# Issuing the two transfers of transposed row maxima from ScalarE's queue instead of SyncE's

**Profiler page.** One profiled execution on the slowest core, in us unless ns is written; L12 is line 12 of the kernel. 1 busy time (PEld: TensorE's weight loads), 2 busy tenths in 40 slices (PEclk: granted clock), 3 DMA queues, 4 the chain that ended last, 5 costly groups with the idle time before them and its releaser, 6 DMA issues. The chain is left out here.

```text
span 575.4 us, 12777 instructions
## 1 busy us (share of the span) xinstructions
PE 527.3 (92%) x4556; PEld 369.5 (64%) x4556; DVE 460.6 (80%) x1495; ACT 303.6 (53%) x607; POOL 186.4 (32%) x358
## 2 busy tenths in 40 slices
PE   1778799999999999999999999999989988999996
PEld 0567576666767567667666676744545777878884
DVE  6567879988988988998998888776754798779754
ACT  1421457676665766765767666664757033314040
POOL 6080123532322623232262232232644361333200
PEclk9988899999999999999999999976969999999999
DMA  8636562862853848538376495377944341404021
GB/s 289 223 103 89 70 75 49 157 97 57 111 77 56 109 123 107 80 59 110 59 94 89 65 116 76 58 106 233 315 141 171 85 157 30 146 9 151 15 74 73
DMA packets 48341, 61.96 MB, mean 108 GB/s; under 512 B 8820, under 2 KB 24500, under 8 KB 48278
## 3 DMA queue, kind: packets, MB, share of 16 engines
q1 hardware_dynamic: 47510, 60.35, 52.1%
q0 software_dynamic: 768, 0.79, 0.4%
HBM read 26.91 MB, written 8.66 MB: 62 GB/s over the span
## 5 line engine op out<-in xcount | busy, mean ns | idle before, releaser
L668 DVE CUSTOM_DVE_ANT_0 bank<-bank,tri 128x512 f32<-128x512 f32 (+3 forms) x512 | 240.9, 511 | 42.3 <-PE bank L394 39.0
L618 ACT ACTIVATE PR<-bank 128x512 f32<-128x512 f32 (+1 forms) x384 | 192.2, 528 | 75.8 <-PE bank L410 72.3
L782 POOL TENSOR_SCALAR_AFFINE_SELECT PR<-PR 128x256 f32<-128x256 f32 x256 | 98.2, 420 | 273.4 <-ACT PR L618 273.3
L394 PE MATMUL bank<-KS,QS 48*128 48x512 f32 (+3 forms) x512 | 143.6, 343 | 7.6 <-DVE MB L668 3.9
L410 PE MATMUL bank<-QS,KS 50*128 50x512 f32 (+3 forms) x512 | 139.6, 359 | 3.9 <-ACT PR L618 3.6
L471 PE MATMUL bank<-HT,WQ 64*128 64x512 f32 (+1 forms) x372 | 110.1, 405 | 1.6 <-DVE HT L1528 1.5
L471 PE MATMUL bank<-HT,WK 64*128 64x512 f32 (+1 forms) x372 | 109.3, 404 | 0.0
L394 PEld LDWEIGHTS bank<-KS,QS 48*128 48x128 f32 x512 | 88.7, 192 | 28.5 <-issue 11.8
L410 PEld LDWEIGHTS bank<-QS,KS 50*128 50x128 f32 x512 | 82.8, 192 | 18.2 <-ACT PR L618 13.0
L450 PE MATMUL bank<-PR,V 128*17 128x512 f32 (+3 forms) x1024 | 87.5, 463 | 0.0
L668 DVE DVE_READ_ACCUMULATOR2_ANT MB<- 128x1 f32 x512 | 71.2, 139 | 0.0
(11 more groups left out here) (130 smaller groups left out, 559.9 us busy)
## 6 DMA issues: line engine op xcount, KB each, us to landing
QS<-QE SPq DMA_DIRECT2D x90, 128.0 KB, 4.4
KS<-KE SPq DMA_DIRECT2D x90, 128.0 KB, 6.5
ao_dram<-AO SPq DMA_DIRECT2D x16, 256.0 KB, 3.5
wm_late<-in_wmod SPq DMA_DIRECT2D x8, 512.0 KB, 6.6
AON<-ao_dram SPq DMA_DIRECT2D x4, 1024.0 KB, 8.3
X<-in_x SPq DMA_DIRECT2D x16, 256.0 KB, 5.4
out<-T SPq DMA_DIRECT2D x16, 256.0 KB, 2.0
XH<-in_x SPq DMA_DIRECT2D x3, 1024.0 KB, 7.3
```

The source lines that it names most:

```text
L394: mm = nc.tensor.matmul(MX[ring_bank[entry]][:, off:off + n], QS[rows(h, 48), f, j, qb * 128:(qb + 1) * 128], KS[rows(h, 48), f, j, 0:n], ...
L618: nc.scalar.activation(PR[:, gi, 2 * h + jj, FILL_OFF[s]:FILL_OFF[s] + n], ST[h][:, 0:n], ACT.Exp, scale=HD ** -0.5).then_inc(s_ex[h], 1)
L668: last = nc.vector.tensor_tensor_reduce(out=bank_[:, off:off + n], in0=bank_[:, off:off + n], in1=tri[:, L - n:L], scale=1.0, scalar=NEG, ...
L782: last = nc.gpsimd.affine_select(out=part, in_=part, compare_op=ALU.is_ge, fill=0.0, base=0, pattern=[[0, 2], [1, 128]], channel_multiplie ...
```

**Old kernel.**

- median of 3 runs: 573.56 us
- profiled execution, its own time: 577.16 us
- its span: 575.4 us
- mean granted clock of TensorE: 0.958
- TensorE busy: 527.3 us (92%)
- VectorE busy: 460.6 us (80%)
- ScalarE busy: 303.6 us (53%)
- GpSimd busy: 186.4 us (32%)

**Task.**

```python
h = _layernorm(x) * (1 + ca) + sa
q, k, v = (h @ W.T + b, split in 32 heads of 16, for W in Wq, Wk, Wv)
scores = einsum('bhqd,bhkd->bhqk', q, k) / sqrt(16);  causal mask;  att = softmax(scores)
x = x + ga * ((att @ v) @ Wo.T + bo)
h = _layernorm(x) * (1 + cb) + sb
x = x + gb * (h @ W_base.T + b_base + mixture of 4 rank-8 LoRA experts)
```

**Change tried.** The two issues, and the wait for the copy ahead of them, move from SyncE's list to ScalarE's, right behind the copy. Sources, destinations and semaphores stay.

```diff
@@ act_slot
             if k == 1 and o >= 0:
                 act_max_rows(act, b, 2 * o + 1)
+                send_max_rows(act, b, 2 * o + 1)
             if k == 7 and not final:
                 act_max_rows(act, b, 2 * o + 2)
+                send_max_rows(act, b, 2 * o + 2)
@@
-        def sp_max_rows(sp, b, e):
+        def send_max_rows(act, b, e):
             f, gi = (e // 2) % 4, e % 2
-            sp.wait_ge(s_mtd, at(b, 8, e + 1))
+            act.wait_ge(s_mtd, at(b, 8, e + 1))
             for h in range(2):
-                sp.dma_start(QS[64 * h + SHIFT_ROWS:64 * h + SHIFT_ROWS + 2, f, 2 * gi:2 * gi + 2, :]
+                act.dma_start(QS[64 * h + SHIFT_ROWS:64 * h + SHIFT_ROWS + 2, f, 2 * gi:2 * gi + 2, :]
                              .rearrange("p j t -> p (j t)").bitcast(F32),
                              MT[4 * QB * h:4 * QB * (h + 1), :].bitcast(F32))\
                     .then_inc(s_mrow[gi], 16)
@@ sp_slot
-            if k == 1 and o >= 0:
-                sp_max_rows(sp, b, 2 * o + 1)
-            if k == 7 and not final:
-                sp_max_rows(sp, b, 2 * o + 2)
```

**Effect.** New time over old: 1.0507, so slower.

The changed kernel takes 603.41 us (601.59 to 605.53, 4 runs) against 574.68 us of the kernel before on the same chips (572.52 to 576.57): ratio 1.0507, 95% interval 1.047 to 1.0545, 28.7 us more. The two profiled executions have spans of 599.9 and 575.4 us, 24.5 us apart. They took 601.61 us, one of the shorter runs of the changed kernel, and 577.16 us, longer than each of the four of the kernel before; that is why their distance is less than 28.7 us.

What follows compares the result with a forecast made beforehand. TensorE was taken as the bound, busy 96.60 of 100 us, closely coupled to ScalarE. 31 visits of 0.87 us made 27 us, less what comes back, likeliest loss 20 to 22 us: 594 us, range 583 to 603.

Steps and rivals of the forecast that it cites:

- An issue costs ScalarE what it costs SyncE: Between ScalarE's copy of the maxima and the exponentials of slot 2 or 8: the pair of issues takes 1.26 us.
- The second exponential is on TensorE's path, and TensorE starts 0.7 to 1.0 us later at a visit: At slot 2 or 8, the second exponential ends with no slack before TensorE's next scores; three visits gave 0.9, 0.7, 1.0 us.
- Some comes back: After the visits, existing 13.0 us exponential waits, ScalarE's 70.7 us idle and lower-clock visits hide part, leaving 20 to 22 us.
- gross sum: TensorE's delay over all visits but the first, before anything is hidden: 31 x 0.87 is 27 us.
- SyncE's waits hold nobody up: In SyncE's list, where the two issues stood before: its waits were claimed to delay no one; no size given.
- The way to no change that was named: At ScalarE's issues: each takes little of 0.63 us, a 0.20 us wait hides nearly all, 573 us; within 0.5% chance 0.05.

**Why the prediction missed its range, with the right cause.**

**The cause.** A visit is one of the 32 places where ScalarE copies the row maxima and they are sent; its copies are counted 0 to 31, the even ones at slot 7 and the odd ones at slot 1 of a unit. In the changed kernel ScalarE waits for its copy of the row maxima, then issues two transfers (1.28 us), and only then starts the next two exponentials, 1.35 us behind the copy instead of 0.08 (the copy ends at 228.18, the exponentials start at 229.53). TensorE needs the second of them to empty a score bank and stands still. Its idle time ahead of those score products rose from 3.9 to 24.2 us, by 20.3 us, while the profiled span grew by 24.5 us. Three runs enclose the cause. With the real transfers left on SyncE and only unrelated issues put on ScalarE, the kernel still took 591.7 us with two (a gap of 0.86 us) and 663.3 us with four (2.0 to 3.4 us). With the real issues in ScalarE's queue but one exponential later, where they run beside the exponentials, it took 581.8 us beside 576.7 of the kernel before. The changed kernel took 603.4 beside 574.7. So the place of the issues in ScalarE's list decides, and the queue and SyncE's changed list together add at most the remaining 5 us.

**"An issue costs ScalarE what it costs SyncE": right.** SyncE's pair took 1.26 us at the visit that was read, ScalarE's takes 1.28.

**"The second exponential is on TensorE's path, and TensorE starts 0.7 to 1.0 us later at a visit": right.** At a visit at slot 7, TensorE's next scores moved from 221.91 to 230.24 while the copy moved from 220.53 to 227.91, that is 0.95 us lost; at a visit at slot 1, 233.21 to 242.50 against 231.84 to 240.17, 0.96 us.

**"Some comes back": seen at every other visit, and not for the reasons given.** At that visit at slot 1 the next copy was only 0.44 us later, so 0.5 us came back. The reasons given were waits for exponentials that were there already and ScalarE's idle time. In the kernel before TensorE then waited 0.28 us ahead of a V product for VectorE's KE eviction (at 236.46); in the changed kernel VectorE, which runs on during the stall, had caught up, and that wait is gone. At the visit at slot 7 nothing came back. From copy 8 to copy 28 the shift grew from 3.14 to 17.69 us, 0.73 us per visit, against 0.87 without any return and about 0.7 with the return that was taken: in this stretch the forecast held.

**The step that failed: the term "comes back", 5 to 7 us off the sum, of which 0.7 us net came back.** Part of it was to come from the visits at the lower clock. The prediction let those visits hide more and saw the clock only as a possible gain. Between copies 28 and 31, where the kernel before runs at a lower clock, the changed one lost 3.7 us more, 1.2 per visit, and 3.1 us more behind the last copy. The stretches go with the clock both ways: from copy 29 to 30 the changed kernel won 0.96 us at a mean granted clock of 0.96 instead of 0.78, from copy 30 to 31 it lost 2.99 us at 0.71 instead of 0.77. Earlier, where the kernel before has the full clock, the clock cost time. Busy times in steps of 2 us in the changed kernel, behind copy 4 (clock behind GpSimd's count):

```profile
104.00:106.00 2.00, 1.44 (x8) 0.45 (x11) 1.51 (x6) 1.99 (x5) 1.20 (x3) 0.77 1.10 139
106.00:108.00 2.00, 2.00 (x17) 0.50 (x10) 0.50 (x2) 0.34 (x1) 1.70 (x3) 0.50 1.04 158
108.00:110.00 2.00, 2.00 (x16) 1.70 (x18) 1.14 (x5) 1.09 (x2) 0.00 (x0) 0.88 1.04 376
```

TensorE had idled before, partly in the new wait, and the granted clock fell to 0.50, 1.2 GHz, until about 108.5 us. Sixteen products of attention with V took 2.34 us there, the 16 at another visit 1.27. That one visit moved the next copy by 2.61 us instead of 0.7. At the same visit the clock fell too with two and with four unrelated issues behind the copy (a mean of 0.88 and 0.89 up to the next copy); it stayed at 1.00 in the kernel before, with one of the two real issues there and the other on SyncE, and with the real issues one exponential later. The Trainium skill, "TensorE: Matmul & The Clock Gate", Part 1, describes that idle time throttles TensorE and activity releases it; this trace agrees. Run to run the time goes with the clock in the changed kernel, 601.6 and 601.6 us at mean clocks of 0.952 and 0.949, and 605.5 and 605.2 us at 0.944; the kernel before has runs of 570.5 and 576.3 us both at 0.958, so the mean clock alone does not set it.

**The size.** 594 us was forecast, 20 us more than before, with 603 as the upper end; 603.4 was measured. The gross sum of 27 us (31 visits of 0.87), with nothing taken off, was nearer. The term that was mis-sized is "comes back". In the profiled pair the changed kernel reached its first copy 1.8 us sooner, in a stretch ahead of all visits, so from there on it lost 26.3 us, and only 0.7 us net came back. Against 0.87 us for each visit but the first, 2.8 us came back from copy 8 to 28 and 2.9 us at the visits before, without the one at copy 4. That one took 1.7 us on top, and the stretch from copy 28 to the end 3.3 us (6.8 where four visits would make 3.5). That the gross sum comes so near is in part luck, as returns and extra losses nearly cancel. The 26.3 us are still 2.4 short of the 28.7 between the medians; no trace shows these.

**"SyncE's waits hold nobody up": wrong at one visit.** SyncE's wait for the copy kept three transfers of late weights, 512 KB each, behind the maxima. In the changed kernel they are issued ahead of them; the second transfer of maxima behind copy 28 took 8.90 us from its issue to land and TensorE waited 0.45 us for it, which it never did before. With the issues one exponential later this wait was 3.49 us.

**The way to no change that was named** (an issue costs ScalarE little, and a wait hides it) did not happen for issues right behind the copy. An issue costs ScalarE's list no less one exponential later (0.62 us), but there it is hidden beside an exponential, and the kernel took 581.8 us beside 576.7.

**What to carry to other kernels.**

A transfer issued by a computing engine costs little when the data it waits for is long done, for then the issue runs beside the instruction ahead of it; right behind the instruction that makes the data, wait and issue stand bare, and the next computation pays for both. An engine that is half idle (53% busy here) can have no slack at a given place, so read what its next instruction releases, and how long after. If the issue must move later, check the landing against the reader first: three slots later the issues themselves were nearly free, and the data came too late. And look at what stands behind the wait that moves away: here it had kept large transfers from going ahead of small ones that are needed sooner.

**What was not expected of the hardware.**

- An issue overlaps ScalarE's own work, as with the issues one exponential later: issue at 220.67 for 0.62 us beside an exponential at 220.67 for 0.38 us.
- The same 8 KB cost different issue times: 0.62 to 0.65 us per issue from MT into two partitions of QS, 0.39 each for two issues of 16 identity rows to DRAM, and 0.5 to 0.8 each on average when four were issued in a row.
- Landing is slow beside the issue: mostly 3.3 to 5.0 us for the maxima when they were issued three slots later and TensorE waited for them, and 8.9 us once, from 403.76, in the changed kernel, with the DMA engines loading late weights. The Trainium skill, "DMA: Bandwidth & Descriptors", section "Issuing engines are not separate DMA queues", says that transfers of all issuing engines run on the same 16 engines and interleave; that fits, but no run here separated the engines' load from the rest of the landing time.
- Of the 5 us left with the issues one exponential later, the visit at copy 28, with its late maxima, lost 2.3 us, and 1.4 us came back two visits on, at a mean granted clock of 0.96 instead of 0.77. The 0.1 us by which the exponential still slips costs 0.2 us or less at most visits. The rest is spread over single visits and stays open.
